# Inverting a table of places with one fp32 product a step in place of two bf16 products

### Which function is being tuned?

```python
top_w, top_i = jax.lax.top_k(probs, K)                 # K = 2, of E = 32 (second layer) or 8 (third layer) experts
pos_all = jnp.cumsum(oh, axis=0) - 1                   # the token's place among those of its expert
xe = jnp.zeros((E, C, D), x.dtype).at[flat_e, pos_d].add(x_rep, mode='drop')
he = jax.nn.gelu(jnp.einsum('ecd,edf->ecf', xe, w1) + b1[:, None, :], approximate=False)
```

### Which lines change?

The two bf16 operands of a step (row and sequence) become one fp32 operand that holds the whole token number (128 x sequence + row, made by an iota), so that a step has one product, in fp32, into one PSUM tile. `at` and the block numbers become fp32 as well. In even steps GpSimd makes `at`, in odd steps VectorE makes it. The buffers are eight deep instead of four. At the end VectorE casts the PSUM tile to the token table in one instruction instead of three.

```diff
--- before.py
+++ after.py
@@ -1890,35 +1890,34 @@
 def invert_places(nc, core, name, high, low, blocks, token):
 
 
-    KEEP = 4
+    KEEP = 8
     N = 2 * B
     with ExitStack() as ctx:
         col_i = core.sb("col_i", [P, blocks], mybir.dt.int32, ctx)
-        own_i = core.sb("own_i", [P, 1], mybir.dt.int32, ctx)
-        col = core.sb("col", [P, blocks], BF16, ctx)
-        own = core.sb("own", [P, 1], ctx=ctx)
-        by_row = [core.sb(f"by_row{i}", [P, P], BF16, ctx) for i in range(KEEP)]
-        by_seq = [core.sb(f"by_seq{i}", [P, P], BF16, ctx) for i in range(KEEP)]
-        at = [core.sb(f"at{i}", [P, blocks], BF16, ctx) for i in range(KEEP)]
-        found = core.sb("found", [P, blocks], ctx=ctx)
-        ps_row, ps_seq = (core.ps(n, [P, 512], ctx) for n in ("ps_row", "ps_seq"))
-        s_num, s_low, s_high, s_mm, s_step = (core.sem(f"{name}_{n}", ctx) for n in ("num", "low", "high", "mm", "step"))
+        id_i = core.sb("id_i", [P, B], mybir.dt.int32, ctx)
+        col = core.sb("col", [P, blocks], ctx=ctx)
+        ids = core.sb("ids", [P, B], ctx=ctx)
+        by_low = [core.sb(f"by_low{i}", [P, P], ctx=ctx) for i in range(KEEP)]
+        at = [core.sb(f"at{i}", [P, blocks], ctx=ctx) for i in range(KEEP)]
+        ps = core.ps("ps_place", [P, 512], ctx)
+        s_num, s_low, s_even, s_odd, s_mm, s_step = (
+            core.sem(f"{name}_{n}", ctx) for n in ("num", "low", "even", "odd", "mm", "step"))
         with nc.Block() as block:
 
             @block.gpsimd
             def _(pool):
                 pool.iota(col_i[:, :], [[1, blocks]], base=0, channel_multiplier=0).then_inc(s_num, 1)
-                pool.iota(own_i[:, :], [[0, 1]], base=0, channel_multiplier=1).then_inc(s_num, 1)
+                pool.iota(id_i[:, :], [[S, B]], base=0, channel_multiplier=1).then_inc(s_num, 1)
                 pool.wait_ge(s_num, 2)
                 pool.tensor_copy(col[:, :], col_i[:, :]).then_inc(s_num, 1)
-                pool.tensor_copy(own[:, :], own_i[:, :]).then_inc(s_num, 1)
+                pool.tensor_copy(ids[:, :], id_i[:, :]).then_inc(s_num, 1)
                 pool.wait_ge(s_num, 4)
-                for n in range(N):
-                    b, k = n // 2, n % 2
+                for b in range(B):
+                    n = 2 * b
                     if n >= KEEP:
                         pool.wait_ge(s_mm, n - KEEP + 1)
-                    pool.tensor_scalar(at[n % KEEP][:, :], col[:, :], high[k][:, b:b + 1], None, ALU.is_equal
-                                       ).then_inc(s_high, 1)
+                    pool.tensor_scalar(at[n % KEEP][:, :], col[:, :], high[0][:, b:b + 1], None, ALU.is_equal
+                                       ).then_inc(s_even, 1)
 
             @block.vector
             def _(dve):
@@ -1928,26 +1927,26 @@
                     b, k = n // 2, n % 2
                     if n >= KEEP:
                         dve.wait_ge(s_mm, n - KEEP + 1)
-                    dve.tensor_scalar(by_row[n % KEEP][:, :], col[:, 0:P], low[k][:, b:b + 1], own[:, 0:1], ALU.is_equal,
-                                      ALU.mult).then_inc(s_low, 1)
-                    dve.tensor_scalar(by_seq[n % KEEP][:, :], col[:, 0:P], low[k][:, b:b + 1], float(b), ALU.is_equal,
+                    if k == 1:
+                        dve.tensor_scalar(at[n % KEEP][:, :], col[:, :], high[1][:, b:b + 1], None, ALU.is_equal
+                                          ).then_inc(s_odd, 1)
+                    dve.tensor_scalar(by_low[n % KEEP][:, :], col[:, 0:P], low[k][:, b:b + 1], ids[:, b:b + 1], ALU.is_equal,
                                       ALU.mult).then_inc(s_low, 1)
                 dve.wait_ge(s_mm, N)
-                dve.tensor_copy(found[:, :], ps_row[:, 0:blocks]).then_inc(s_step, 1)
+                dve.wait_ge(s_step, 1)
+                dve.tensor_copy(token[:, 0:blocks], ps[:, 0:blocks]).then_inc(s_step, 1)
                 dve.wait_ge(s_step, 2)
-                dve.scalar_tensor_tensor(found[:, :], ps_seq[:, 0:blocks], float(S), found[:, :], ALU.mult, ALU.add
-                                         ).then_inc(s_step, 1)
-                dve.wait_ge(s_step, 3)
-                dve.tensor_copy(token[:, 0:blocks], found[:, :]).then_inc(s_step, 1)
-                dve.wait_ge(s_step, 4)
 
             @block.tensor
             def _(pe):
                 for n in range(N):
-                    pe.wait_ge(s_low, 2 * n + 2)
-                    pe.wait_ge(s_high, n + 1)
-                    pe.matmul(ps_row[:, 0:blocks], by_row[n % KEEP][:, :], at[n % KEEP][:, :], start=n == 0, stop=n == N - 1)
-                    pe.matmul(ps_seq[:, 0:blocks], by_seq[n % KEEP][:, :], at[n % KEEP][:, :], start=n == 0, stop=n == N - 1
+                    b, k = n // 2, n % 2
+                    pe.wait_ge(s_low, n + 1)
+                    if k == 0:
+                        pe.wait_ge(s_even, b + 1)
+                    else:
+                        pe.wait_ge(s_odd, b + 1)
+                    pe.matmul(ps[:, 0:blocks], by_low[n % KEEP][:, :], at[n % KEEP][:, :], start=n == 0, stop=n == N - 1
                               ).then_inc(s_mm, 1)
```

### What did one profiled run look like?

One profiled execution on the slowest core, in us unless ns is written; L12 is line 12 of the kernel. 1 busy time (PEld: TensorE's weight loads), 2 busy tenths in 40 slices (PEclk: granted clock), 3 DMA queues, 4 the chain that ended last, 5 costly groups with the idle time before them and its releaser, 6 DMA issues. The chain is left out here.

```text
span 5267.1 us, 154533 instructions
## 1 busy us (share of the span) xinstructions
PE 3995.4 (76%) x48781; PEld 2727.0 (52%) x48782; DVE 3231.0 (61%) x6671; ACT 2616.5 (50%) x5841; POOL 2597.2 (49%) x3915
## 2 busy tenths in 40 slices
PE   4999648999999999999999763599129747950466
PEld 2555325666666666666666451388016526950263
DVE  3455457888888888888888766422240255433367
ACT  3444326777777777777777560144028611210337
POOL 1334125666666666666666401844644236445112
PEclk9999768999999999999999866699559857975687
DMA  3222024545444554455445220265114311221101
GB/s 100 71 77 79 14 40 138 143 139 141 140 142 142 141 143 139 141 140 142 142 141 143 82 61 3 49 128 121 50 46 133 100 49 40 64 54 42 39 27 32
DMA packets 627205, 495.11 MB, mean 94 GB/s; under 512 B 112450, under 2 KB 556300, under 8 KB 626828
## 3 DMA queue, kind: packets, MB, share of 16 engines
q1 hardware_dynamic: 595948, 453.48, 30.6%
q0 software_dynamic: 17664, 36.21, 3.9%
q10 hardware_dynamic: 13472, 3.95, 0.3%
HBM read 292.75 MB, written 162.05 MB: 86 GB/s over the span
## 5 line engine op out<-in xcount | busy, mean ns | idle before, releaser
L856 DVE TENSOR_REDUCE f_rowmax<-f_ps_s 128x8 f32<-128x1024 f32 x1024 | 1246.3, 1217 | 318.9 <-PE f_ps_s L661 316.4
L788 ACT ACTIVATE f_probs<-f_ps_st 128x512 f32<-128x512 f32 x2048 | 1125.0, 605 | 78.8 <-PE f_ps_st L682 18.3
L255 PE MATMUL pT<-ident,xn 128*128 128x128 f32 x512 | 137.2, 426 | 596.0 <-ACT xn L280 472.3
L704 PE MATMUL f_ps_o<-f_probs,f_vpad 128*32 128x128 f32 x16384 | 554.3, 276 | 1.6 <-ACT f_probs L788 1.0
L564 POOL TENSOR_TENSOR f_q_half<-f_q_full,f_zeros 128x256 f16<-128x256 f32 x256 | 186.3, 728 | 629.9 <-ACT f_k_full L771 629.9
L868 DVE RECIPROCAL f_recip<-f_sums 128x128 f32<-128x128 f32 x512 | 482.7, 943 | 3.4 <-DMA f_sums<-f_o_sb 3.4
L795 ACT ACTIVATE f_o_sb<-f_ps_o 128x256 f32<-128x256 f32 x512 | 196.7, 384 | 536.3 <-PE f_ps_o L704 536.3
L704 PEld LDWEIGHTS f_ps_o<-f_probs,f_vpad 128*32 128x32 f32 x16384 | 416.8, 110 | 63.5 <-issue 1.3
L714 PE MATMUL f_ps_misc<-f_w_o,f_o_norm 128*128 128x128 f32 x2048 | 365.5, 301 | 95.4 <-POOL f_o_norm L603 94.8
L255 PEld LDWEIGHTS pT<-ident,xn 128*128 128x128 f32 x512 | 92.2, 217 | 639.7 <-DVE xn L231 603.8
L661 PE MATMUL f_ps_s<-f_kst,f_qbd 48*128 48x128 f16 x8192 | 408.7, 219 | 11.7 <-issue 6.3
(11 more groups left out here) (325 smaller groups left out, 8654.7 us busy)
## 6 DMA issues: line engine op xcount, KB each, us to landing
f_qbd<-f_q_dram SPq DMA_DIRECT2D x512, 192.0 KB
f_kst<-f_k_dram SPq DMA_DIRECT2D x512, 96.0 KB
f_k_dram<-f_k_half SPq DMA_DIRECT2D x256, 128.0 KB, 2.5
f_q_dram<-f_q_half SPq DMA_DIRECT2D x256, 128.0 KB, 2.3
f_sums<-f_o_sb SPq DMA_DIRECT2D x512, 64.0 KB
x_qbd<-x_q_dram SPq DMA_DIRECT2D x128, 192.0 KB
f_k_dram<-f_k_half SPq DMA_DIRECT2D x256, 64.0 KB, 2.4
f_q_dram<-f_q_half SPq DMA_DIRECT2D x256, 64.0 KB, 2.2
```

What stands on the lines that cost most here:

```text
L255: mm = pe.transpose(pT[par][:, j * S:(j + 1) * S], xn[keep][:, j, :], core.ident[:, :])
L704: mm = pe.matmul(ps_o[32 * s:32 * s + 32, cols], vpad[par][i][0:NK, c, s, :], probs[n][0:NK, 2 * (c // 2) + s % 2, part:part + S], start=c ...
L788: act.activation(probs[i][0:NK, n, :], ps_st[n % 3][0:NK, :], ACT.Sigmoid if sigmoid else ACT.Exp, scale=scale).then_inc(s_prob, 1)
L856: dve.tensor_reduce(strided(rowmax[i][:, :], 4 * p, [[HEADS, P], [8, 2], [1, 2], [2, 2]]), strided(ps_s[:, :], 0, [[1024, P], [512, 2], [2 ...
```

### What were the times without the change?

| what | us |
|---|---|
| time, median of 3 runs | 5251.85 (5247.65 to 5259.94) |
| profiled execution, its own time | 5269.24 |
| profiled execution, span | 5267.1 |
| first inversion (second layer), from the constants to the token table | 3269.07 to 3370.63 |
| second inversion (third layer), the last cast begins at | 4385.59 |
| TensorE busy over the span | 3995.4 (76%) |
| VectorE busy over the span | 3231.0 (61%) |
| GpSimd busy over the span | 2597.2 (49%) |

### What was predicted before the run?

Mostly VectorE's pace was to bound the inversions, a few steps TensorE's: 113 + 4 for the slow start - 1 for the end is 116 us, 63 less than 179, giving 5189 us, range 5168 to 5223.

### Did it help?

The edit saved 1.5% of the run time.

The changed kernel takes 5177.27 us (median of 4 runs, 5172.0 to 5193.7); the kernel before, timed beside it, 5255.9 us (4 runs, 5247.65 to 5276.74). The ratio is 0.985 (95% interval 0.9813 to 0.9887). The profiled execution took 5176.78 us, its span is 5174.9 us.

A forecast was written before the change was run, and what follows sets the result against it.

The forecast's parts named there:

- both inversions lie wholly on the path: Both inversions, about 100 and 79 us: no expert stage runs beside them, so each microsecond saved there shortens the time.
- in the second inversion VectorE and GpSimd stretch each other: Second inversion before the change: GpSimd busy 77.91 of 79 us, VectorE 76.09, each lengthening the other.
- VectorE would set the pace after the change: Steps of both inversions: most go at VectorE's pace, a few at TensorE's.
- VectorE's three instructions take 0.90 us for two steps in the first inversion and 0.86 us in the second: Steps of both inversions: 64 x 0.90 + 64 x 0.86 = 113 us, from 0.25 to 0.3 us an instruction plus hindrance.
- what lies around the steps: Both inversions outside the 113 us of steps: 4 us added for the slow start, 1 us off for the shorter end.
- TensorE's clock would rise soon: TensorE in the inversions: granted 0.50 before, then busy without a break, so its clock is expected to rise soon.
- the 4 us for the slow start: Start of the inversions: a few steps go at TensorE's pace before its clock rises, adding 4 us.
- the rival in which it stays at 0.50 and only 32 us are saved: Both inversions: TensorE's clock stays at 0.50 all along, some 32 us saved, 5220 us; no separate chance given.
- TensorE in fp32 fits at full clock, 0.31 us a step, and not at half clock, 0.62 us: TensorE's product: 0.31 us a step, under the others' 0.45; at half clock 0.62 and 0.53 us, 147 us in all.
- the rival in which the loads of the fp32 operands come on top: Both inversions: clock low, operand loads not hidden, adding 0.31 and 0.26 us a step; steps 220 us, 5293 us; slower: 0.03.
- The reading that each fp32 product leaves two records: TensorE's profile records: one fp32 product is taken to leave two, at 0.124 us per 128-column record in the expert stage.
- GpSimd needs about 0.75 us for its one compare of two steps: GpSimd in the inversions: compares halved to 64, about 0.75 us for two steps.

### Why was the prediction right, and where it missed?

**Main cause.** Before, GpSimd set the pace of both inversions: 128 compares, one a step, busy 99.83 of 101 us in the first, with VectorE idle 37 us. Leaving half of them to VectorE, which the single operand had made room for, is what gained. The two inversions went from 182.2 to 98.1 us. With the single fp32 product alone (all compares on GpSimd) they took 166.7 us and the kernel 5253.94 us; with the split alone (two bf16 products) 138.7 us and 5227.68 us. Both of these had the eight buffers, which by themselves count for little: with four in the changed kernel the inversions took 103.0 us. The parts give 15.5 and 43.5 us by themselves and 84.1 us together: 25 us come only from the two together, since each alone leaves one engine full, GpSimd with 128 compares or VectorE with five instructions for two steps (1.09 us).

**That both inversions lie wholly on the path: right.** Nothing ran beside them (ScalarE at 0.00 us, DMA at a share of 0.00 or 0.01), and 84.1 us less in the traces of the inversions stand against 78.6 us less in the medians, whose interval (0.9813 to 0.9887) allows 59 to 98 us.

**That in the second inversion VectorE and GpSimd stretch each other: half right.** VectorE's operands were stretched, to 420 and 329 ns from 315 and 251 ns. GpSimd's compare wasn't stretched by the second of them: with it left out, the second inversion took 82.9 us, not less than 80.1.

**That VectorE would set the pace after the change: right.** It is idle 0.7 us in an inversion. With one more compare on it for two steps, and none on GpSimd, the kernel took 5201.45 us and the inversions 25.4 us more, and each instruction cost VectorE as much as with GpSimd at work. But GpSimd was as full: no run shows that an inversion would have become shorter with less work for VectorE alone.

**That VectorE's three instructions take 0.90 us for two steps in the first inversion and 0.86 us in the second, 113 us in all: this term was mis-sized.** They measured 0.73 and 0.72 us, 64 x 0.73 + 64 x 0.72 = 93 us. The forecast took the mean durations of 251 and 315 ns as the time that an instruction costs, 0.75 to 0.9 us for three, and leaned to the upper end since GpSimd and VectorE would hinder each other. But the instructions overlap: each of 296 to 355 ns begins 0.21 or 0.26 us after the one before it. And once the clock was up there was no hindrance of VectorE in the first inversion, where a compare took it 0.21 us and an operand 0.26 us with GpSimd at work and without. The inversions gained 84.1 us in place of the 63 us forecast, 21 us more: 20 from this term and 3 from the start, which was 182.2 us in the traces and 179 in the forecast, less 2 for what lies around the steps, 5 us in place of 4 - 1 = 3.

**That TensorE's clock would rise soon: right; the 4 us for the slow start: too much.** The clock was 0.50 over the first 4 us of the first inversion, 0.73 on average over the next 5, and 1.00 from then on. So the rival in which it stays at 0.50 and only 32 us are saved fell. The first inversion, 49.8 us, is 64 x 0.73 = 46.7 us and 3.1 us for constants, start and end together, so little is left for the start: VectorE and GpSimd ran ahead into the eight buffers while TensorE was slow. With four buffers the two inversions were 4.9 us longer, nearly 3 of them at the start.

**That TensorE in fp32 fits at full clock, 0.31 us a step, and not at half clock, 0.62 us: right in kind, somewhat high.** With every product done twice, a product took 0.27 us at full clock; at the start of the changed kernel, at half clock, 0.54 us. Both hold the weight loads, so the rival in which the loads of the fp32 operands come on top (220 us for the steps, 5293 us) fell too. The reading that each fp32 product leaves two records was right (256 for 128 steps).

**That GpSimd needs about 0.75 us for its one compare of two steps: right.** It took 46.4 us for 64 in the first inversion and 45.5 us in the second, 0.73 and 0.71 us each. It idled only 0.5 and 0.1 us and ended its last compare within 0.6 us of VectorE's last operand, so the traces show no room in it. With all compares on GpSimd, and VectorE idle 30.0 us in the first inversion, one took only 0.654 us: the compare got longer beside a VectorE without a break. Why the two came out at the same pace stays open.

The time, 5177 us, lies 12 us under the 5189 us predicted. That it came so near is in part luck: the inversions beat the forecast by 21 us, a third of the forecast gain, but the medians fell by 5.5 us less than the inversions did, and the kernel before, timed beside the change, had 5255.9 us in place of the 5251.85 us that the forecast started from.

### What carries over to other kernels?

Where one engine does one instruction a step and another has idle time, moving half of the first one's instructions gains only as much as the second has room for; look first for instructions of the second that can be merged, since here the two parts gave 59 us apart and 84 us together. Cost a row of back-to-back instructions by the distance of their starts in the timeline, not by their mean duration. A product that would be too slow at TensorE's half clock may be fine when it keeps TensorE busy, and deeper buffers cover some of the microseconds until the clock is up (eight in place of four saved 4.9 us in two inversions). A high busy share doesn't tell that an engine sets the pace: look whether its instructions have become longer than elsewhere, and leave one out.

### What did the runs show of the hardware?

- GpSimd's compare of 128 x 160 took 0.654 us in fp32 and 0.668 us in bf16 with one VectorE instruction a step beside it, 0.775 us in bf16 with two, and 0.73 us in fp32 beside a VectorE busy without a break. Half the bytes gained it nothing. Its compare of 128 x 136 took 0.60 us in fp32 beside one instruction and in bf16 beside two, 0.63 us in bf16 beside one, and 0.71 us in fp32 beside a VectorE without a break.
- VectorE's bf16 operands had a shorter distance (by the timeline of the split kernel, 0.16 us from the second operand to the next instruction at its best) than its fp32 ones (0.26 us), but there 0.31 us passed to the next instruction where GpSimd had just begun a compare. In fp32, with eight buffers and the clock up, no such hold was seen in the first inversion; with four buffers two steps took 0.77 us there in place of 0.73.
- TensorE, busy 56.07 of 69 us with two bf16 products a step, was left at 0.50 in that window of the first inversion; busy without a break with one fp32 product, it had 1.00 within 7.5 us of its first product. Busy time in the profile doesn't tell the two levels apart: with one fp32 product a step and all compares on GpSimd, it was busy 54.38 of 70 us and had 1.00.
